# Three T matrices of a block's first round on ScalarE, in place of one, in a graph attention kernel

### Which function is being tuned?

```python
# per head h; f1, f2 are two projections of Wh
e    = leaky_relu(f1[:, None] + f2[None, :], 0.2)
attn = softmax(where(adj > 0, e, NEG), axis=-1)
h    = attn @ Wh
```

### Which lines change?

In the first round of each block, ScalarE makes T of chunks 3, 5 and 7 where it made only that of chunk 7. The T of chunk 3 comes after the signs of the next round's first pair, those of chunks 5 and 7 after the signs of its second pair. VectorE leaves out the T of chunks 3 and 5 in that round, and two waits are added before shifts that overwrite a w buffer which ScalarE now reads. The other rounds keep their order.

```diff
+    ON_ACT, FIRST_ON_ACT = (U - 1,), (3, 5, U - 1)
...
-            def t_part(m, jq):
-                h, R, u = m // NIB, m * ROUNDS + jq, U - 1
-                act.wait_ge(w_ready[PAIRS - 1], ONE + R + 1)
-                act.wait_ge(t_used[1], ONE + HALF * R + HALF - 1)
-                nc.scalar.activation(T[1][:, :], low_byte[(PAIRS - 1) % 2], ACT.Relu, scale=ndelta[:, U * jq + u, bass.ds(h, 1)])\
+            def t_part(m, jq, u):
+                h, R, k = m // NIB, m * ROUNDS + jq, u // 2
+                act.wait_ge(w_ready[k], ONE + R + 1)
+                act.wait_ge(t_used[1], ONE + HALF * R + k)
+                nc.scalar.activation(T[1][:, :], low_byte[k % 2], ACT.Relu, scale=ndelta[:, U * jq + u, bass.ds(h, 1)])\
                     .then_inc(t_ready[1], 1)
             def rounds(m, s, last):
                 for k in range(AHEAD, PAIRS):
                     signs(m, s, 0, k)
-                with act.Fori(1, ROUNDS) as jq:
+                signs(m, s, 1, 0)
+                t_part(m, 0, 3)
+                signs(m, s, 1, 1)
+                t_part(m, 0, 5)
+                t_part(m, 0, U - 1)
+                for k in range(AHEAD, PAIRS):
+                    signs(m, s, 1, k)
+                with act.Fori(2, ROUNDS) as jq:
                     for k in range(AHEAD):
                         signs(m, s, jq, k)
-                    t_part(m, jq - 1)
+                    t_part(m, jq - 1, U - 1)
...
-                if u < U - 1:
+                if u not in (FIRST_ON_ACT if isinstance(jq, int) and jq == 0 else ON_ACT):
                     dve.wait_ge(t_used[b], ONE + n)
...
             def shift(m, jq, k):
                 R = m * ROUNDS + jq
+                first = isinstance(jq, int) and jq == 0
+                if k == 0 and not first:
+                    dve.wait_ge(t_ready[1], ONE + HALF * R - 1)
                 if k == 1:
                     dve.wait_ge(t_ready[1], ONE + HALF * R)
+                if k == 3 and first:
+                    dve.wait_ge(t_ready[1], ONE + HALF * R + 2)
```

More of the change, by code:

```diff
@@ L801, in rounds @@
                         signs(m + 1, 1 - s, 0, k)
-                t_part(m, ROUNDS - 1)
+                t_part(m, ROUNDS - 1, U - 1)
             act.wait_ge(f1_loaded[0], ONE + 16)
```

### What does the profiler show before the change?

The page is one execution under the profiler, slowest core; times in us unless marked ns, Lnnn a source line. Parts: engine busy times, 40 slices in busy tenths (PEclk is TensorE's granted clock), DMA queues, the critical chain, the costliest instruction groups (busy, mean ns, idle before and its releaser), DMA issues. The chain is left out here.

```text
span 4704.2 us, 202397 instructions
## 1 busy us (share of the span) xinstructions
PE 3996.1 (85%) x86306; PEld 3575.9 (76%) x86306; DVE 3875.3 (82%) x6033; ACT 3248.5 (69%) x2323; POOL 225.5 (5%) x104
## 2 busy tenths in 40 slices
PE   4497999999999687999999999768799999999580
PEld 4345999998989644989989899733799999999350
DVE  5535999999999896999999999897677777777657
ACT  5435999999999544999999999643556555555422
POOL 0032000000000032000000000024000000000000
PEclk7698999999999898999999999989899999999785
DMA  8732101111011163011110111154101010100525
GB/s 336 271 139 93 41 27 36 40 36 40 27 36 31 58 230 131 27 36 36 36 45 27 36 36 36 27 193 162 55 18 49 18 49 18 54 13 9 203 105 214
DMA packets 260148, 361.40 MB, mean 77 GB/s; under 512 B 79200, under 2 KB 177504, under 8 KB 251904
## 3 DMA queue, kind: packets, MB, share of 16 engines
q1 hardware_dynamic: 255872, 352.42, 22.0%
q10 hardware_dynamic: 4224, 8.39, 0.5%
HBM read 242.35 MB, written 118.42 MB: 77 GB/s over the span
## 5 line engine op out<-in xcount | busy, mean ns | idle before, releaser
L779 ACT ACTIVATE y<-f1b,f 128x2048 int8<-128x2048 f32 (+1 forms) x1536 | 2492.2, 1707 | 104.0 <-DVE w L841 72.2
L930 PE MATMUL acc<-val,S 128*128 x40960 | 1844.9, 202 | 54.0 <-issue 14.0
L930 PE MATMUL acc<-val,T 128*128 x40960 | 1783.1, 200 | 1.3 <-ACT T L786 1.3
L930 PEld LDWEIGHTS acc<-val,S 128*128 128x128 bf16 x40960 | 1655.5, 99 | 106.2 <-issue 90.6
L930 PEld LDWEIGHTS acc<-val,T 128*128 128x128 bf16 x40960 | 1625.0, 99 | 1.9 <-issue 1.6
L819 DVE TENSOR_TENSOR y<-y,mask 128x1024 int32<-128x1024 int32 (+1 forms) x768 | 799.0, 1040 | 37.1 <-ACT y L779 37.0
L786 ACT ACTIVATE T<-w,ndelta 128x2048 bf16<-128x2048 int8 (+1 forms) x192 | 328.4, 1710 | 542.8 <-PE acc L930 362.0
L826 DVE TENSOR_SCALAR S<-y,beta 128x2048 bf16<-128x2048 int16 (+1 forms) x768 | 507.6, 661 | 186.0 <-PE acc L930 185.7
L830 DVE TENSOR_SCALAR T<-y,beta 128x2048 bf16<-128x2048 int16 (+1 forms) x768 | 508.0, 661 | 126.3 <-PE acc L930 125.7
L826 DVE TENSOR_SCALAR S<-w,beta 128x2048 bf16<-128x2048 int16 (+1 forms) x768 | 505.8, 659 | 0.3 <-PE acc L930 0.2
L841 DVE TENSOR_SCALAR w<-y 128x1024 int32<-128x1024 int32 (+1 forms) x768 | 456.9, 595 | 0.0
(11 more groups left out here) (144 smaller groups left out, 1791.2 us busy)
## 6 DMA issues: line engine op xcount, KB each, us to landing
adj_raw<-in_adj SPq DMA_DIRECT2D x32, 2048.0 KB, 9.8
values<-vh SPq DMA_DIRECT2D x64, 520.0 KB, 2.7
val<-values SPq DMA_DIRECT2D x64, 520.0 KB, 3.9
f1b<-f_rows SPq DMA_DIRECT2D x32, 1024.0 KB, 5.3
attended<-part SPq DMA_DIRECT2D x48, 512.0 KB, 3.3
values<-vh SPq DMA_DIRECT2D x32, 516.0 KB, 2.7
val<-values SPq DMA_DIRECT2D x16, 1032.0 KB, 5.4
x<-in_x SPq DMA_DIRECT2D x16, 1024.0 KB, 6.0
```

What stands on the lines that cost most here:

```text
L779: nc.scalar.activation(sign_byte[k][:, 1 - byte, :], f1b[s][:, 0, :], ACT.Sign, bias=f12[:, U * jq + 2 * k + byte, bass.ds(H + h, 1)]).the ...
L930: last = nc.tensor.matmul(acc[:, c // CPB, at:at + D1], M[u % 2][:, c * P:(c + 1) * P], val[:, U * jq + u, v0:v0 + D1], start=False, stop= ...
```

### How long did it take before?

| | before |
|---|---|
| median of 3 runs | 4701.59 us (4701.49 to 4703.75) |
| profiled execution, own time | 4706.49 us |
| profiled execution, span | 4704.2 us |
| TensorE matmul busy | 3996.1 us (85%) |
| VectorE busy | 3875.3 us (82%) |
| ScalarE busy | 3248.5 us (69%) |
| signs on ScalarE, line 779 | 1536, 2492.2 us busy, 104.0 us idle before |
| T on ScalarE, line 786 | 192, 328.4 us busy, 542.8 us idle before |
| mean granted TensorE clock | 0.918 |

### What happened to the run time?

Run time stayed within half a per cent, up by 0.37%.

The changed kernel takes 4721.95 us (median of 6 runs, 4718.24 to 4725.1), the kernel before 4704.8 us (6 runs, 4701.49 to 4706.73). The ratio is 1.0037, with a 95% interval of 1.0024 to 1.0050: slower by 17 us, where 16 us less were forecast.

A forecast was written before the change was run, and what follows sets the result against it. VectorE bound the 2048-wide blocks at 74.0 us; after the change ScalarE's chain would, at 72.1 + 0.2 + 1.2 = 73.5 us. About 0.5 us over some 31 blocks saves 16 us: 4686 us, between 4670 and 4702.

The forecast's parts named there:

- some 31 such blocks: Blocks 2048 wide in two layers: about 0.5 us saved in each of some 31, 16 us in all.
- ScalarE's 5.7 us wait of the first round: First round, before ScalarE's own T: its wait for VectorE's shift would hold two added operations of about 1.9 us.
- VectorE set the pace of ordinary blocks: Blocks 2048 wide: VectorE, nearly always busy, sets the 74.0 us pace, with ScalarE's work of 68.3 us close behind.
- The prediction's bound of 72.7 us for two T: Blocks 2048 wide: taking two T, 1.3 us, from VectorE gives about 72.7 us if nothing else bound.
- about 0.5 us left per ordinary block: Blocks 2048 wide: of VectorE's 1.3 us only about 0.5 remain, as ScalarE's chain of 73.5 us sets the block.
- ScalarE's work of 72.1 us: Per block 2048 wide: ScalarE's 68.3 us plus 3.8 us for two added operations.
- 0.2 us of waiting before the T of chunk 3: First round: ScalarE's first T waits 0.2 us until TensorE has used the T before it in buffer T[1].
- 1.2 us between the T of chunks 5 and 7: First round: with no signs between these T, ScalarE waits out TensorE's 1.17 us of matmuls on the fifth.
- the prediction's way to the other side: First wait stays 0.8 us, handoffs cost more, VectorE's next shift waits: block 74.3 us, time 4711 us; slower had chance 0.10.
- The 74.0 us for a block: Baseline time of a block 2048 wide in two layers, taken as 892.25 - 818.26.
- The third layer: Blocks of 1024, bound by TensorE, where ScalarE's T waits 6.10 us: nothing expected from the change.

### Why was the prediction wrong?

The forecast was 4686 us, 16 us faster; the kernel became 17 us slower. The miss has two parts of about one size: a cost of some 14 us or more at the start of the layers, which the forecast put at nothing, and a gain of 16 us in the other blocks, which did not come. Below, a first block is the first of a layer's 16 blocks, and all others are ordinary; the reading of the sums is what VectorE does in the first round of an ordinary block, when it takes the sums of the block before out of PSUM.

**The main cause of the slowdown: the first block of each layer.** The forecast multiplied a gain by "some 31 such blocks" and priced the layers' first blocks at nothing. The two extra operations were to fit in ScalarE's 5.7 us wait of the first round. But ScalarE earns that wait by working ahead through the block before, and a layer's first block has none before it. There, in the first two layers, ScalarE sets the pace: it was busy all 77.74 us of the first layer's first block before the change. The two extra T made it busy 4.1 us longer. TensorE stood 5.66 us for the T of chunk 3 and restarted at a granted clock of 0.50 (1.2 GHz), so ScalarE then waited 2.1 us for TensorE. The first block grew from 77.7 to 84.0 us in the first layer and to 83.4 us in the second. With the old order in first blocks alone the kernel took 4704.58 us against 4704.78 us for the one before. This was visible in the trace of the kernel before, where in the first layer's first block the signs run on end and the first T follows at once, with no idle time:

```profile
425.62 22.84 ACT L779 ACTIVATE y<-f1b,f 128x2048 int8<-128x2048 f32 x12 [8.35 <-DMA f1b<-f_rows]
448.36 1.99 ACT L786 ACTIVATE T<-w,ndelta 128x2048 bf16<-128x2048 int8 x1
```

**Right: VectorE set the pace of ordinary blocks, and gives time back when relieved.** With the T of chunk 3 or that of chunk 5 moved by itself, and not in first blocks, the kernel took 4687.91 and 4692.69 us against 4707.11 us, with ordinary blocks of 73.2 to 73.4 us. The prediction's bound of 72.7 us for two T (74.0 less 1.3 us) was too low: VectorE's time without waits fell by 0.97 us for the two.

**Wrong: about 0.5 us left per ordinary block.** They stayed at 73.9 us on average in the first layer and 73.8 us in the second. The forecast added ScalarE's work of 72.1 us, 0.2 us of waiting before the T of chunk 3 and 1.2 us between the T of chunks 5 and 7, 73.5 us in all. Measured over 14 blocks of the first layer these are 72.12 us, 0.28 us on average and 1.54 us, 73.9 us in all. So ScalarE's work was right, and the term most off is the last: the forecast counted TensorE's matmuls on the T of chunk 5 at 1.17 us; they took 1.27 us, with about 0.13 us for the handoff on either side. Filling that wait with a sign did not help: the ordinary blocks changed by about 0.1 us at most, since a wait for VectorE of 1.4 us came in its place.

What was left out is the other direction: whether each T comes in time for TensorE, which uses S and T strictly in turn. Behind the T of chunk 3 and two signs of 1.9 us each, the T of chunk 5 starts 14.8 to 15.9 us after the reading of the sums begins, and TensorE waits 0.2 to 0.96 us for it in every ordinary block of the first two layers. VectorE, which needs TensorE to give back its S buffer, then waits too: 0.95 us more per block, against 0.97 us saved. With the T of chunk 3 or of chunk 5 moved alone, and first blocks left in the old order, TensorE's waits before its T matmuls come to 1.4 and 1.3 us in the whole kernel, against 29.6 us, and the gain is there in both. So it is shown that the second T beside the first takes the gain back; that it does so by coming late to TensorE is argued and not shown, since no run moves both T and brings that one in time. It may not be all: with the sign put between, TensorE waited less than 0.15 us for that T in five of 30 blocks, and these still took 73.5 us.

**The wait before the T of chunk 3** was forecast at 0.2 us and is 0.28 us on average, so its size was nearly right. But it is 0 in two blocks out of three and 0.65 to 0.88 us in the third, which is 74.4 to 74.7 us long (a layer's last block apart). There TensorE's first three sets of matmuls after the reading take 2.01, 1.95 and 1.95 us, and the clock granted in that stretch is 0.50. This is half of the prediction's way to the other side, in which a first wait of 0.8 us made a block of 74.3 us. The other half, that VectorE's next shift waits for the late T, did not happen: on the page after VectorE has 0.0 us of idle time before its shifts.

**How the baseline was read.** The 74.0 us for a block came from one pair of rows. Block times before go 74.2, 73.95, 73.6 us in turn, 73.93 us on average in the first layer and 73.71 us in the second. A forecast of 73.5 us, compared with those means, leaves 0.2 to 0.4 us and not 0.5 us.

**The third layer** was to be untouched. Its first block is 0.5 us longer, and its ordinary blocks are longer by 0.27 to 0.30 us at first and by less and less after, 1.5 us in all. With the old order in first blocks alone this is gone (64.83 us on average, 64.84 us before), and with the T of chunk 3 alone moved, first blocks included, it is back: the first block takes 73.06 us against 72.19 us and the next four 65.11 to 65.25 us. So this too comes from the layer's first block. How it does stays open: with both T moved and a sign put between those of chunks 5 and 7 the layer shows no such loss (71.62 and 64.81 us).

### What carries over to other kernels?

Slack that an engine shows in steady state may be earned by running ahead of the blocks before; at the start of a pipeline it is not there, so cost the first pass by itself and give it its own order if need be. When work moves to another engine, check two things at each handoff: how long the new engine waits, and whether its result is there when an in-order consumer asks for it; here the first alone was worth little, and the second is the likeliest reason why the gain was lost. And moving less can bring more: one of the two T matrices alone, kept out of the first block, was worth 19 us (chunk 3, 0.37%) or 14 us (chunk 5), while both, first block included, lost 17 us and, without it, brought nothing.

### What did the runs show of the hardware?

TensorE's idle time costs more than its own length. Each reading of the sums (VectorE taking a finished block's sums out of PSUM) leaves it idle for 3.12 us, and the windows after it show the lower clock. These are windows of the changed kernel around the reading that starts at 807.47 (stretch, its length, busy time and count of PE, PEld, DVE, ACT, POOL, granted clock, DMA share, GB/s):

```profile
800.00:807.00 7.00, 6.79 (x207) 6.49 (x202) 7.00 (x11) 7.00 (x4) 0.00 (x0) 1.00 0.02 8
811.00:814.00 3.00, 3.00 (x58) 3.00 (x58) 2.07 (x3) 3.00 (x3) 0.00 (x0) 0.50 0.00 0
...
817.00:822.00 5.00, 5.00 (x163) 4.98 (x160) 5.00 (x7) 4.41 (x3) 0.00 (x0) 1.00 0.46 105
```

How many sets of 32 matmuls run at the lower clock varies from block to block, and in the first layer the pattern of long and short blocks repeats about every three blocks, before and after the change. A set takes 1.95 to 2.0 us at the lower clock and 1.17 us at the higher. So TensorE is done with the second T between 8.5 and 10.1 us after the reading begins, a spread as large as the 1.3 us of VectorE's work that was moved.

The Trainium skill (TensorE: Matmul & The Clock Gate, under "Loop structure matters more than you think") says that VectorE's copying of results out of PSUM between output tiles does not break TensorE's warmth, in a loop where the next tile's matmuls follow immediately. This case lacks that condition: the next block uses the same accumulators that are being read, so TensorE stands 3.12 us, and the granted clock behind it is 0.50.
